# Another order of the pieces in the first stretch of a four-layer network kernel: a second hand-over list for five engines

### What does this kernel compute?

```
def _layernorm(x, axis=-1, eps=1e-05): ...            # (x - mean) / sqrt(var + eps)

x = x + tanh(g_xattn[0]) * _L0_xattn_ref(_layernorm(x), ctx, ctx, mask, ...)   # 16 heads of 8, 77 keys, softmax over the keys
x = x + tanh(g_ffn[0])   * _L0_ffn_ref(_layernorm(x), W, b, Wg, bg)            # 8 experts, the best 2 by softmax
x = x + tanh(g_xattn[1]) * _L1_xattn_ref(_layernorm(x), ctx, ctx, ...)         # 2 x 77 keys, softmax over the 512 tokens, 2 layernorms
x = x + tanh(g_ffn[1])   * _L1_ffn_ref(_layernorm(x), ...)                     # 8 experts, the best 1
x = x + tanh(g_xattn[2]) * _L2_xattn_ref(_layernorm(x), ctx, 32, ...)          # the best 32 of 77 keys
x = x + tanh(g_ffn[2])   * _L2_ffn_ref(_layernorm(x), ...)                     # expert by position
x = x + tanh(g_xattn[3]) * _L3_xattn_ref(ctx, ctx, _layernorm(x), ...)
x = x + tanh(g_ffn[3])   * _L3_ffn_ref(_layernorm(x), ...)                     # 8 experts, the best 2
```

### What does the change do?

Only `ORDER_A` is exchanged, by another order of the same 199 pieces; no piece is added, dropped or changed, and `ORDER_C` and the loops stay. The setup `N0` comes behind `Q00`; the first scores `S00` come behind `Q10` and ahead of `Q01`, `Q02` and `Q03`; `X00` comes ahead of `V01` and `E12`; `B03`, `U03` and `V03` of the last batch come ahead of some pieces of `X2`; behind `X53` the pieces `R10`, `R20` and `L32` have other places between those of batch 3.

```diff
 ORDER_A = words(
-    "P00 P01 P10 P02 P03 P11 P12 P13 N0 Q00 Q10 I00 I10 Q01 Q02 Q03 S00 S10 S20 Q11 S30 S01 A00 A10 A20 A30 Q12 Q13 "
-    "S11 J00 S21 S31 S02 J10 G00 S12 G10 A01 G20 A11 A21 E00 A31 E10 E20 E30 J01 B00 S22 S32 J11 G01 G11 A02 A12 G21 "
-    "B10 A22 E01 E11 E21 E31 B01 U00 A32 S03 J02 J12 S13 B11 G02 S23 G12 S33 U10 A03 G22 B20 A13 A23 A33 V00 U20 V10 "
-    "J03 B21 J13 E02 E12 V01 X00 X10 X20 E22 U01 X30 U11 E32 B02 X40 G03 X50 Y00 Y10 U21 Y20 G13 G23 Z00 Z10 V11 B12 "
-    "X01 Z20 E03 E13 U02 X11 X21 E23 Z30 U12 B22 L00 X31 X41 X51 L10 E33 V02 L20 Y01 L30 Y11 V12 U22 B03 B13 U03 X02 "
-    "B23 U13 X12 X22 R00 V03 U23 X32 V13 X42 X52 Y21 Y02 X03 Y12 R10 X13 Z01 Y22 Z11 X23 Z21 X33 X43 X53 R20 Z31 Z02 "
-    "Y03 L01 Y13 Z12 Y23 Z03 Z22 Z13 L11 Z23 Z32 L02 L21 L12 L31 Z33 L22 L32 L03 R01 L13 L23 R11 R02 L33 R21 R12 R03 "
-    "R22 R13 R23 ")
+    "P00 P01 P02 P10 P03 P11 P12 Q00 N0 I00 Q10 S00 S10 S20 I10 S30 P13 Q01 Q11 Q02 Q03 A00 A10 A20 S01 A30 Q12 S11 "
+    "J00 Q13 J10 S21 S31 G00 S02 G10 S12 G20 A01 A11 A21 E00 E10 A31 E20 J01 E30 J11 S22 G01 S32 G11 B00 A02 G21 B10 "
+    "A12 A22 A32 E01 E11 E21 E31 J02 S03 U00 B01 S13 J12 G02 B11 B20 S23 B21 S33 G12 U10 A03 G22 A13 A23 V00 A33 U01 "
+    "U20 E02 V10 J03 X00 V01 X10 J13 X20 U11 E12 X30 X40 X50 E22 Y00 Y10 E32 G03 G13 Y20 G23 B02 U21 V11 U02 B12 Z00 "
+    "B22 E03 Z10 X01 V02 Z20 E13 Z30 X11 U12 E23 L00 X21 X31 X41 L10 X51 E33 L20 B03 U22 Y01 B13 V12 L30 U03 X02 U13 "
+    "B23 X12 R00 V03 U23 V13 X22 Y11 X32 X42 X52 Y02 Y21 X03 Z01 Y12 X13 Y22 X23 Z11 X33 Z02 Z21 X43 X53 Z12 Z31 Y03 "
+    "Y13 R10 L01 Y23 Z03 Z22 Z13 L11 Z32 R20 Z23 L02 L21 L31 L12 Z33 L22 L03 R01 L32 L13 L23 R11 R02 L33 R21 R03 R12 "
+    "R13 R22 R23 ")
```

### Where does the old version spend its time?

One profiled execution on the slowest core, in us unless ns is written; L12 is line 12 of the kernel. 1 busy time (PEld: TensorE's weight loads), 2 busy tenths in 40 slices (PEclk: granted clock), 3 DMA queues, 4 the chain that ended last, 5 costly groups with the idle time before them and its releaser, 6 DMA issues.

```text
span 853.6 us, 12648 instructions
## 1 busy us (share of the span) xinstructions
PE 671.0 (79%) x3729; PEld 441.4 (52%) x3729; DVE 590.9 (69%) x1857; ACT 302.7 (35%) x697; POOL 216.2 (25%) x225
## 2 busy tenths in 40 slices
PE   3788969789878999767689866779998982499990
PEld 2454535452342343235489634657765552499980
DVE  3576686967687777877545578388877686477673
ACT  4122313145324455433276254044152341144332
POOL 4210100301212032113334531023112237234431
PEclk9999999999989999985599755699999995699995
DMA  8999999400000000000121300000004001112216
GB/s 279 251 159 158 175 159 161 62 1 1 0 1 1 25 1 13 1 0 10 41 56 56 99 0 0 1 1 1 1 2 198 24 23 47 41 49 55 65 52 173
DMA packets 70360, 52.20 MB, mean 61 GB/s; under 512 B 5248, under 2 KB 67644, under 8 KB 70057
## 3 DMA queue, kind: packets, MB, share of 16 engines
q1 hardware_dynamic: 66729, 44.26, 27.8%
q0 software_dynamic: 3584, 7.37, 2.6%
HBM read 22.07 MB, written 29.55 MB: 60 GB/s over the span
## 4 chain that ended last, share of the span: by engine, by line
PE 44%; DVE 36%; issue 6%; ACT 3%; DMA 3%; DVEq 3%; POOL 2%; SPq 2%; POOLq 0%
PE pa L1889 5%; DVE x L692 5%; PE pa L532 5%; PE py L547 4%; PE td L582 4%; PE pa L1036 4%; DVE nmax L1366 4%; PE pa L515 3%; DVE g L730 3%; DVE shifted L732 3%; PE py L1898 3%; PE td L490 3%; DVE bn_st L628 2%; PE py L1047 2%; DVEq L1783 2%
## 5 line engine op out<-in xcount | busy, mean ns | idle before, releaser
L892 POOL TENSOR_TENSOR rstd_x<-var,mhalf 128x4 f32<-128x4 f32 x32 | 33.4, 1043 | 252.2 <-DVE var L635 252.2
L1753 POOL DMA_INDIRECT outputs<-qT,dest x64 | 63.8, 997 | 110.2 <-DVE dest L1836 95.5
L1889 PE MATMUL pa<-xnT,shifted 128*128 128x128 f32 x672 | 86.7, 285 | 1.5 <-DVE shifted L1793 0.8
L1889 PEld LDWEIGHTS pa<-xnT,shifted 128*128 128x128 f32 x672 | 82.9, 201 | 2.3 <-DVE shifted L1793 1.2
L1036 PE MATMUL pa<-qT,K 128*128 128x512 f32 (+1 forms) x160 | 76.8, 616 | 6.0 <-DVE x L692 5.2
L849 ACT ACTIVATE xn_rows<-x,shift_x,rstd_x 128x128 f32<-128x128 f32 x128 | 52.5, 484 | 70.3 <-POOL shift_x L894 70.3
L1161 ACT ACTIVATE prob<-pa,nmax 128x512 f32<-128x512 f32 (+1 forms) x80 | 54.5, 685 | 54.9 <-DVE nmax L1366 53.5
L866 ACT ACTIVATE prob<-pa 128x512 f32<-128x512 f32 (+1 forms) x96 | 49.2, 605 | 46.7 <-PE pa L532 46.7
L1366 DVE TENSOR_REDUCE nmax<-pa 128x1 f32<-128x512 f32 (+1 forms) x80 | 52.7, 685 | 17.3 <-PE pa L1036 16.7
L1793 DVE COPY shifted<-big 128x688 f32 (+1 forms) x72 | 36.8, 511 | 33.6 <-ACT prob L1861 13.6
L1898 PE MATMUL py<-shifted,prob 128*128 128x128 f32 x432 | 58.4, 279 | 1.5 <-DVE prob L1828 1.5
(11 more groups left out here) (232 smaller groups left out, 1249.2 us busy)
## 6 DMA issues: line engine op xcount, KB each, us to landing
rows<-no_row SPq DMA_DIRECT2D x2, 10320.0 KB, 111.4
qT<-rows SPq DMA_DIRECT2D x80, 64.5 KB
big<-in_big SPq DMA_DIRECT2D x1, 4288.0 KB, 12.9
big<-in_big SPq DMA_DIRECT2D x1, 4112.0 KB, 14.9
prob<-outputs SPq DMA_DIRECT2D x12, 256.0 KB, 4.6
x<-in_x SPq DMA_DIRECT2D x4, 256.0 KB, 6.4
W<-in_W SPq DMA_DIRECT2D x2, 512.0 KB, 3.5
outputs<-qT,dest POOLq DMA_INDIRECT x64, 2.4
```

The source lines that it names most:

```text
L1753: pool.indirect_dma_start(w.outputs[:, :], bass.IndirectOffsetOnAxis(ap=w.dest[:, j:j + 1], axis=0), w.tile_y[:, j, :], None).then_inc(s.y ...
L1889: mm = pe.matmul(w.pa[:, bank, i * P:(i + 1) * P], first[:, j, (half * nc + i) * P:(half * nc + i + 1) * P], w.tile_rowsT[:, j * P:(j + 1) ...
```

### How long did it take before?

| | us |
|---|---|
| median of 3 runs | 856.87 (853.4 to 859.47) |
| the profiled execution: time / span | 855.47 / 853.6 |

### Did it help?

Run time went down by 0.96%.

The kernel with the new list took 848.53 us (median of 5, 846.75 to 848.82) beside 857.97 us for the kernel before (5 runs); the ratio is 0.9904, 95% interval 0.9883 to 0.9924, that is 8.2 us less. The profiled execution has a span of 847.0 us, 6.6 us under that of before.

A forecast was written before the change was run, and what follows sets the result against it. The prediction took small waits between TensorE and VectorE, handing pieces over in list order, to bound the first stretch, with neither saturated. It summed 856.9 - 3 (start) - 2 (middle) to about 852 us, range 838 to 866.

The forecast's parts named there:

- no engine is saturated and only idle time can move: First stretch: neither TensorE nor VectorE is saturated, the time is a sum of small waits, and the change moves only idle time.
- scores could start 8 us sooner, of which 3 would be kept: Start: first scores go ahead of Q01, Q02 and Q03, about 2.7 us each; some 8 us sooner, about 3 us kept.
- the work would only be postponed into a stretch where TensorE had under 2 us idle in 20: Start: the query pieces' work is only postponed to where TensorE has little idle time, so only about 3 us is kept.
- the middle would give 2 us, from the second cross-attention: Second cross-attention: a tenth of its 31.7 and 16.7 us waits recovered, 2 to 5 us in either direction, +2 us gain.
- the end was worth 1 us at most: Tail behind X53: as many pieces in almost the same order; moving R10, R20 and L32 gives 1 us at most either way.
- The way to the slower side: New interleaving idles TensorE elsewhere; a TensorE-bound 20 us stretch runs at clock 0.5, about 866 us; slower overall had chance 0.23.

The follow-up runs named there:

- the middle alone: Pieces 28 to 154 in the new order, the first 27 and last 45 in the old, against the kernel before: 859.63 us, ratio 1.0047.
- the new end: Old order up to X03, new order for the last 45 pieces, against the kernel before: 852.42 us, ratio 0.9962.

### Why was the prediction right in its total, and where its terms missed?

**The measured outcome and its cause.** The new list took 8.2 us off the kernel's time (848.53 beside 857.97 us, ratio 0.9904). The gain is the start: with only the first 27 of the 199 pieces in the new order the kernel took 846.82 us beside 856.3, ratio 0.9904, and with only these put back it took 856.98, ratio 1.0013. Of the start two moves matter: the scores of batch 0 ahead of the queries of batches 1 to 3, and the first score piece of batch 1 (S01) behind two thirds of batch 0's attention instead of ahead of it. The first of them alone measured 0.9956, the two together 0.9918. The rest of the change is a loss of 4.0 us in the middle (1.0047 alone) and a gain of 3.3 us at the end (0.9962 alone).

**That no engine is saturated and only idle time can move.** Right but for the start: the instruction counts are the same, so the time came from waits that the order had made and from the clock. But TensorE was busy for all of the 8 us from 34 to 42, at half speed (the last section), and in the new order this low speed ended 11 us earlier. How much of the 8.2 us is that, and how much the order itself, was not separated; the runs show the two together.

**That scores could start 8 us sooner, of which 3 would be kept.** The direction was right, both sizes were off. The scores started 15.2 us sooner (41.8 to 26.6 us): 8.2 are the three query pieces, as forecast, 5.6 are the piece I10, which the prediction left out (4.53 us of TensorE waiting and 1.1 us of work), and the remaining 1.4 come from the order of the pieces ahead of them. TensorE before, at the start:

```profile
26.10 1.84 PE L490 MATMUL td<-sigs,shifted 32*128 32x8 f32 x8 [0.91 <-issue]
32.47 1.01 PE L963 MATMUL ta<-ident,gate 128*8 128x128 f32 x4 [4.53 <-DVE gate L1309]
...
40.66 1.12 PE L477 MATMUL ta<-ident,xn_rows 128*128 128x128 f32 x4
```

and after, with the same turning of a batch (L477):

```profile
43.09 0.65 PE L477 MATMUL ta<-ident,xn_rows 128*128 128x128 f32 x4
44.43 1.13 PE L483 MATMUL ta<-xnT,sq 128*128 128x512 f32 x2 [0.69 <-ACT xnT L838]
```

So the postponed work came back at 0.65 us where it had cost 1.12; in its place the first scores ran at low speed (an L515 pair took 1.23 us at 26.83 and 0.68 at 31.68), so this is no clear gain. The prediction's argument that the work would only be postponed into a stretch where TensorE had under 2 us idle in 20 was the step that failed: it counted TensorE's load and not the chain. The new list puts batch 0's scores to where VectorE had nothing to do. Before, ahead of batch 0's attention, VectorE's shifts of 10 score halves took turns with TensorE's matmuls; earlier scores let VectorE do eight of them while it had been idle (it worked 16.97 us of 20:40 instead of 11.53). The prediction also didn't see S01. With the scores first but S01 still ahead of the attention, VectorE's lead over the kernel before fell from 12.5 us behind the scores to 1.5 us behind the attention, and the time gained was 3.8 us; with S01 moved behind as well, the lead was 6.2 us and the gain 7.0 us. Some 2.8 us of that difference in lead are a fall of the granted clock to 0.50 in the one trace (50 to 56 us), which began while both kernels ran the same pieces, and the intervals of the two times overlap a little, so the size of S01's share is not certain.

**That the middle would give 2 us, from the second cross-attention.** Wrong in sign. The middle alone cost 4.0 us, and the waits that were named, TensorE's sums on VectorE's values and VectorE's maxima on TensorE's scores, went only from 34.3 to 33.4 and from 16.7 to 15.7 us over the stretch. Its loss has two places: in the trace of the whole change the lead falls from 11.5 to 6.9 us between pieces 58 and 67, and from 5.8 to 2.3 between 130 and 149; with the middle alone it falls by 4.5 and by 1.8 us in the same two. In the first, VectorE's 3.4 us reciprocal of batch 2's attention (A32) stands ahead of batch 1's expert pieces and no longer behind them, and VectorE starts these at 145.4 us instead of 141.5 with the middle alone. That is a candidate and no more: which of the moves costs most wasn't tried and stays open.

**That the end was worth 1 us at most, since it holds as many pieces in almost the same order.** Wrong: 3.3 us, alone. The prediction named R10, R20 and L32 as what moves. It overlooked that Z02, the turning of batch 2's rows for its projection, goes from behind the last piece of batch 3's attention (X53) to ahead of it, so that the projection itself (Z12) can follow X53 at once. Before, VectorE's share of Z12 stood between two parts of batch 3's layernorm (Y13 and Y23) and held up the second for 1.86 us; with the new end it is done before them, and the next link of that batch's chain (Z03) came 2.7 us earlier, of which 2.3 us were left at the end of the stretch.

**The total.** Forecast 856.9 - 3 - 2 = 852 us in a range of 838 to 866, measured 848.53 us. The two misses of the middle (a gain of 2 expected, a loss of 4 measured) and of the start and the end (3 and 0 expected, 8.2 and 3.3 measured) partly cancel: the terms as measured give 8.2 - 4.0 + 3.3 = 7.5 us for the forecast 5. That the total came out near is luck, not a sign that the terms were right. The way to the slower side, a 20 us stretch at a granted clock of 0.5 (10 us more, which makes 867 and not 866), did not come: the page after shows the granted clock at 5 or 6 tenths in slices 19, 20, 24, 25, 34, 35 and 40, where it was 5 or 6 tenths before as well. The lower bound, 838, has no sum of its own.

### What carries over to other kernels?

Where several engines run one hand-written list, read the chain and not only the load: a piece that is put in front of a ready one can cost its time, however free the engines look on average, as 13.87 us of work in 20 did here. Put first what feeds an idle engine (the first scores), and put work of the next batch inside a step during which the partner engine waits anyway, not ahead of it. Check the clock of both traces, by the column and by the duration of one operation, before comparing two of them: one fall of it was worth 2.8 of 4.7 us here. A change of a whole list should be cut where both lists hold the same pieces and timed by parts: here one part of three made 8.2 us, one lost 4.0, one made 3.3, and the start with the end and the old middle would give 0.9904 x 0.9962 = 0.987 if they add as the others do, which wasn't run.

### What did the hardware show that was not expected?

**TensorE ran at half speed while its granted clock read 1.00.** In the kernel before, the same turning of a batch's four tiles (L477, 4 matmuls) took 1.12 us at 40.66 us and 0.66 us at 369.59; after, 0.65 us at 43.09. In the windows 26:34 and 34:42 of the kernel before the granted clock is shown as 1.00:

```profile
26.00:34.00 8.00, 3.37 (x15) 2.68 (x16) 5.75 (x14) 0.48 (x1) 5.12 (x5) 1.00 1.01 242
34.00:42.00 8.00, 8.00 (x32) 5.64 (x32) 2.03 (x9) 1.50 (x4) 0.00 (x0) 1.00 1.23 159
```

yet the matmuls last as long as at 387.43 us, where L477 took 1.11 us and the row of 380:400 shows a granted clock of 0.50, the lower level of 1.2 GHz. The low speed holds from the first matmuls on: the pair L938 took 0.71 us at 10.65 us, and 0.34 at 41.40 us in the kernel after. By the durations it ended at about 42.5 us before, when TensorE had worked without a gap since 32.47 after 4.53 us of idling, and at about 31.5 us after, where that gap was gone: an L515 pair at 30.68 us took 1.02 and the next 0.68. So in these first 40 us the duration of one operation tells the speed and the column doesn't, and the 8.00 us busy of 34:42 are, by an estimate from these durations, some 5 us of work at full clock (8 x 0.65 / 1.12 = 4.6). The Trainium skill, page "TensorE: Matmul & The Clock Gate", section "Seeing it yourself", warns that the clock events in a trace were "observed to be unreliable" on trn2; this trace agrees, 1.12 us under a shown clock of 1.00.

**A small VectorE operation lasted until a GpSimd one ended.** The same comparison of 128x32 elements (L663) takes 0.20 us elsewhere:

```profile
28.43 3.04 DVE L663 TENSOR_TENSOR g<-g 128x32 f32<-128x32 f32 x1
...
27.73 3.69 POOL L1216 TENSOR_TENSOR x<-x,p_bias 128x512 f32<-128x512 f32 x3
```

It ended at 31.47 us, GpSimd's adds at 31.42 us. It held up I10, and was 2.8 of the 4.53 us for which TensorE waited there. In the two runs with the scores first GpSimd's three adds for the later batches come later, L663 takes 0.20 us again, and TensorE has scores to do. The GPSIMD Engine Reference of the Trainium skill, section "Specifications", says that GpSimd and VectorE share their interfaces to SBUF, with contention for VectorE instructions with two SBUF inputs; the instruction here has two such inputs, and the trace agrees, 3.04 us for 0.20.
